# Receiver gathers of a graph network's edge pass issued during the aggregation stage before it

**Profile.** One profiled execution on the slowest core, in us unless ns is written; L12 is line 12 of the kernel. 1 busy time (PEld: TensorE's weight loads), 2 busy tenths in 40 slices (PEclk: granted clock), 3 DMA queues, 4 the chain that ended last, 5 costly groups with the idle time before them and its releaser, 6 DMA issues. The chain is left out here.

```text
span 3210.8 us, 59214 instructions
## 1 busy us (share of the span) xinstructions
PE 2576.5 (80%) x13912; PEld 1849.3 (58%) x13912; DVE 1647.8 (51%) x6063; ACT 1116.2 (35%) x2563; POOL 1700.5 (53%) x1797
## 2 busy tenths in 40 slices
PE   1187888895569999588888888888865699999997
PEld 1166666694468888444444444444444577777765
DVE  5476766626657777312211222221245478888886
ACT  0177777700025555321111111111100154455554
POOL 0377777610012222477777777777700166666666
PEclk6589889855579999799999999999975699999998
DMA  8377777653479999633333333333334566666664
GB/s 329 95 206 210 205 210 207 181 157 104 137 216 317 324 320 318 192 89 89 88 90 91 92 91 90 90 89 87 91 100 137 166 181 199 200 200 199 197 199 138
DMA packets 660906, 539.33 MB, mean 168 GB/s; under 512 B 66095, under 2 KB 560025, under 8 KB 660820
## 3 DMA queue, kind: packets, MB, share of 16 engines
q1 hardware_dynamic: 548436, 360.13, 38.8%
q0 software_dynamic: 61696, 155.10, 16.0%
q10 hardware_dynamic: 50688, 23.09, 2.5%
HBM read 359.72 MB, written 178.34 MB: 168 GB/s over the span
## 5 line engine op out<-in xcount | busy, mean ns | idle before, releaser
L1505 POOL DMA_INDIRECT got<-h,idx_h x784 | 759.9, 969 | 239.3 <-issue 239.3
L793 POOL DMA_INDIRECT xx<-in_x,idx_t x392 | 376.0, 959 | 139.2 <-issue 117.7
L1580 DVE TENSOR_TENSOR mb<-psM,b2B 128x512 f32<-128x512 f32 x98 | 67.8, 692 | 679.0 <-PE psM L1540 679.0
L821 ACT ACTIVATE hh<-xx,nmr,rstd 128x128 f32<-128x128 f32 x784 | 310.9, 479 | 0.3 <-PE psT L908 0.2
L1203 PE MATMUL psAf<-ohf,rowsf 128*128 128x128 f32 x704 | 178.0, 434 | 156.6 <-DMA rowsf<-m_rows 76.8
L1561 ACT ACTIVATE G<-psH,b1c 128x512 f32<-128x512 f32 x196 | 134.7, 687 | 479.2 <-PE psH L1534 479.2
L1734 ACT ACTIVATE z<-v,nmr,rstd 128x128 f32<-128x128 f32 x392 | 161.5, 482 | 308.6 <-DVE nmr L1761 308.6
L1203 PEld LDWEIGHTS psAf<-ohf,rowsf 128*128 128x128 f32 x704 | 155.0, 325 | 179.5 <-issue 127.8
L1523 PE MATMUL psT<-ident,got 128*128 128x128 f32 x784 | 108.7, 283 | 169.7 <-DMA got<-h,idx_h 169.7
L854 DVE BATCH_NORM_STATS2 stat<-xx 128x6 f32<-128x128 f32 x784 | 160.3, 277 | 162.0 <-issue 117.8
L1668 POOL TENSOR_TENSOR y<-z,gammaB 128x512 f32<-128x512 f32 x98 | 124.7, 1273 | 212.6 <-DVE o L1772 129.8
(11 more groups left out here) (269 smaller groups left out, 5237.9 us busy)
## 6 DMA issues: line engine op xcount, KB each, us to landing
pt<-part SPq DMA_DIRECT2D x196, 256.0 KB, 4.5
part<-ztile SPq DMA_DIRECT2D x7, 3584.0 KB
xx<-in_x SPq DMA_DIRECT2D x98, 256.0 KB, 4.8
db<-local_rows SPq DMA_DIRECT2D x98, 256.0 KB
h_rows<-hh SPq DMA_DIRECT2D x98, 256.0 KB, 3.1
rows<-h_rows SPq DMA_DIRECT2D x392, 64.0 KB, 3.3
x<-in_x SPq DMA_DIRECT2D x98, 256.0 KB
x1b<-xo POOLq DMA_DIRECT2D x98, 256.0 KB
```

What stands on the lines that cost most here:

```text
L793: nc.gpsimd.indirect_dma_start(out=xx[g % 8][:, 4 + j, :], out_offset=None, in_=x[:, :], in_offset=bass.IndirectOffsetOnAxis(ap=idx_t[:, g ...
L821: ins = nc.scalar.activation(hh[r4][:, j, :], xx[r4][:, j, :], ACT.Relu, bias=nmr[q][:, j:j + 1], scale=rstd[q][:, j:j + 1])
L1505: nc.gpsimd.indirect_dma_start(out=got[g % 4][:, c, j, :], out_offset=None, in_=h1[:, :], in_offset=bass.IndirectOffsetOnAxis(ap=idx_h[:, ...
```

**Starting point.**

| what | value |
|---|---|
| median of 3 runs | 3220.91 us (3219.15 to 3221.56) |
| profiled execution: its own time / its span | 3212.3 us / 3210.8 us |
| PE busy, share of the span | 2576.5 us (80%) |
| POOL busy | 1700.5 us (53%) |
| DVE busy | 1647.8 us (51%) |
| ACT busy | 1116.2 us (35%) |
| DMA read / written | 359.72 MB / 178.34 MB |

**Computes.**

```
h1 = relu(layernorm(x + aggregated attention messages of layer 0))      # node rows, 50000 x 128
msg_in = concat([h1[src], h1[dst], edge_features])                      # per edge
m = gelu(msg_in @ W1 + b1) @ W2 + b2
agg = segment_sum(m, dst) / max(count, 1)
upd = gelu(concat([h1, agg]) @ U1 + b3) @ U2 + b4
out = x1 + layernorm(upd + h1) * gamma + beta
```

**Patch.** 141 receiver tiles (the first two tiles of even chunks and the first of odd chunks, of the first 94 chunks) are gathered by POOL during the aggregation into buffers of their own. POOL waits for the group of node rows that the last receiver of a pair of chunks needs (`ready`, from the last edge of every second chunk), counted by `l_h` five groups late, so that the stores have landed. The stores of `x1b` and `h1` go from POOL's queue to ACT's. `h1` becomes the first part of the far-part buffer `part1`; layer 1 has a far-part buffer of its own, `part2`, which ACT's queue fills with zeros during the edge pass. TensorE transposes a tile from either buffer, and its loop is written out instead of rolled.

```diff
-        h1 = dram("h1", [NPAD + P, D])
-        part = dram("part", [NB + XT, P, P])
+        part1 = dram("part1", [NB + XT, P, P])
+        part2 = dram("part2", [NB + XT, P, P])
+        h1 = part1[0:NB + 1].rearrange("b p n -> (b p) n")
...
+                    link(nc.vector.tensor_scalar(ready[:, :], last_pair[:, 1::2, 0, 1], 9, None, ALU.arith_shift_right))
+                    link(nc.vector.tensor_scalar(ready[:, :], ready[:, :], float(NQ - 1), 5.0, ALU.min, ALU.add))
...
+        EARLY = 94
...
+        dst0 = [sb_in(early)(f"dst0_{n}", [P, D]) for n in range(EARLY)]
+        dst1 = [sb_in(early)(f"dst1_{n}", [P, D]) for n in range(EARLY // 2)]
...
                 @block.gpsimd
                 def _(pool):
-                    def emit(i, q, live):
-                        g3, q3, _ = before(i, q, 3, 4)
-                        g5, q5, _ = before(i, q, 5, 4)
-                        if live(3):
-                            held(pool, l_new, g3 + 1)
-                            pool.dma_start(x1_g[bass.ds(g3, 1)].rearrange("g p j d -> (g p) j d"), xo[q3][:, :, :]).then_inc(l_st[q3], 16)
-                        if live(5):
-                            held(pool, l_h, g5 + 1)
-                            pool.dma_start(h1_g[bass.ds(g5, 1)].rearrange("g p j d -> (g p) j d"), ho[q5][:, :, :]).then_inc(l_ho[q5], 16)
...
+                    def fetch(tile, g, j):
+                        nc.gpsimd.indirect_dma_start(
+                            out=tile[:, :], out_offset=None, in_=h1[:, :],
+                            in_offset=bass.IndirectOffsetOnAxis(ap=idx_h[:, g, j, 1:2], axis=0)).then_inc(l_early, 16)
+
+                    for n in range(EARLY // 2):
+                        held(pool, l_h, pool.value_load(ready[0:1, n:n + 1], min_val=5, max_val=NQ + 4))
+                        fetch(dst0[2 * n], 2 * n, 0)
+                        fetch(dst1[n], 2 * n, 1)
+                        fetch(dst0[2 * n + 1], 2 * n + 1, 0)
+                    pool.wait_ge(l_early, 16 * (EARLY + EARLY // 2))
...
                 @block.scalar
                 def _(act):
...
                             nc.scalar.activation(std[q3][:, :], mv[q3][:, :, 1], ACT.Sqrt, bias=eps[:, :]).then_inc(l_std, 1)
+                            held(act, l_new, g3 + 1)
+                            act.dma_start(x1_g[bass.ds(g3, 1)].rearrange("g p j d -> (g p) j d"), xo[q3][:, :, :]).then_inc(l_st[q3], 16)
                         if live(0):
                             act.wait_ge(l_agg, g + 1)
                             past(act, l_mm, g - 3)
                             nc.scalar.copy(aT[q][:, :, :], psA[q % 2][:, :, :]).then_inc(l_aT, 1)
+                        if live(5):
+                            held(act, l_h, g5 + 1)
+                            act.dma_start(h1_g[bass.ds(g5, 1)].rearrange("g p j d -> (g p) j d"), ho[q5][:, :, :]).then_inc(l_ho[q5], 16)
...
+                    act.sem_inc(l_h, 5)
...
+                def early_of(g):
+                    return 0 if g >= EARLY else 1 + (g % 2 == 0)
...
-                                for j in range(4):
+                                for j in range(early_of(g) if c else 0, 4):
                                     nc.gpsimd.indirect_dma_start(
                                         out=got[g % 4][:, c, j, :], out_offset=None, in_=h1[:, :],
...
-                                        ins = nc.tensor.transpose(psT[u][c][:, j, :], got[q][:, c, j, :], ident[:, :])
+                                        tile = got[g % 4][:, c, j, :]
+                                        if c == 1 and j < early_of(g):
+                                            tile = (dst1[g // 2] if j else dst0[g])[:, :]
+                                        ins = nc.tensor.transpose(psT[g % 2][c][:, j, :], tile, ident[:, :])
...
                                 nc.scalar.copy(gT[q][:, 0, :], psT[u][0][:, :, :].rearrange("p j e -> p (j e)")).then_inc(m_src, 1)
+                                act.dma_start(part2_z[bass.ds(g, 1)].rearrange("g p n -> (g p) n"), zero4[:, :]).then_inc(m_clear, 16)
```

More of the change, by code:

```diff
@@ L218, in _ @@
                     for c in range(0, NB, 56):
-                        sp.dma_start(part[c:c + 56].rearrange("(g b) x d -> g (b x d)", b=4)
+                        sp.dma_start(part1[c:c + 56].rearrange("(g b) x d -> g (b x d)", b=4)
                                      .rearrange("g (p n) -> p g n", p=P),
@@ L531, in gnn_kernel @@
         inv_t = sb("inv_t", [P, NQ, 4])
+        ready = sb("ready", [1, NQ // 2], I32)
         with ExitStack() as ctx:
@@ L559, in gnn_kernel @@
             psD = ctx.enter_context(nc.psum_tensor("psD", [P, 2], F32))
+            last_pair = sb("last_pair", [1, NQ, 4, 2], I32)
+            t_last = sem("t_last")
+            t_pair = sem("t_pair")
             t_edge = sem("t_edge")
@@ L605, in _ @@
                     sp.dma_start(dst_flat.rearrange("(c t p) o -> c t (p o)", t=4, p=P), rawf[:, 1, :, :]).then_inc(t_dst, 16)
+                    sp.wait_ge(t_last, 1)
+                    sp.dma_start(last_pair[:, :, :, :], idx_t[P - 1:P, :, :, :]).then_inc(t_pair, 16)
                     sp.wait_ge(t_local, 1)
@@ L673, in _ @@
                     link(nc.vector.tensor_copy(idx_t[:, :, :, 0].rearrange("p c t -> p t c"), psI[0][:, :, 0:NQ]))
+                    dve.sem_inc(t_last, 1)
                     dve.wait_ge(t_win, 16 * G7)
@@ L685, in _ @@
                     nc.vector.tensor_tensor(idx_h[:, :, :, :].rearrange("p c t k -> p c (t k)"), h_a[:, :, :], h_b[:, :, :], ALU.add)
+                    dve.wait_ge(t_pair, 16)
+                    link(nc.vector.tensor_scalar(ready[:, :], last_pair[:, 1::2, 0, 1], 9, None, ALU.arith_shift_right))
+                    link(nc.vector.tensor_scalar(ready[:, :], ready[:, :], float(NQ - 1), 5.0, ALU.min, ALU.add))
                     dve.wait_ge(t_row, 1)
@@ L1135, in places_of, with far_sums @@
             return places
-        def far_sums(t, table, weighted):
+        def far_sums(t, table, part, weighted):
             with ExitStack() as ctx:
@@ L1238, in far_sums @@
             end_section()
-        far_sums("1", h_rows, True)
+        far_sums("1", h_rows, part1, True)
+        weights = ExitStack()
+        sb = sb_in(weights)
+        W1s = sb("W1s", [P, 2, HID])
+        W1e = sb("W1e", [DE, HID])
+        W2s = sb("W2s", [P, 2, D])
+        U1s = sb("U1s", [P, 2, HID])
+        U2s = sb("U2s", [P, 2, D])
+        b1c = sb("b1c", [P, 2])
+        b2B = sb("b2B", [P, D])
+        b3c = sb("b3c", [P, 2])
+        b4B = sb("b4B", [P, D])
+        gammaB = sb("gammaB", [P, D])
+        half = sb("half", [P, 4])
+        zero4 = sb("zero4", [P, 4 * P])
+        early = ExitStack()
+        dst0 = [sb_in(early)(f"dst0_{n}", [P, D]) for n in range(EARLY)]
+        dst1 = [sb_in(early)(f"dst1_{n}", [P, D]) for n in range(EARLY // 2)]
         with ExitStack() as ctx:
@@ L1276, in gnn_kernel @@
             l_new = sem("l_new")
+            l_early = sem("l_early")
             l_stat = sem("l_stat")
@@ L1286, in gnn_kernel @@
             h1_g = h1[0:NPAD].rearrange("(g p j) d -> g p j d", j=K, p=P)
-            part_g = part[0:NB].rearrange("(g j) p n -> g p j n", j=K)
+            part_g = part1[0:NB].rearrange("(g j) p n -> g p j n", j=K)
             with nc.Block() as block:
@@ L1355, in emit @@
                         g4, q4, turn4 = before(i, q, 4, 4)
+                        g5, q5, _ = before(i, q, 5, 4)
                         if live(3):
@@ L1371, in _ @@
                     pipelined(act, emit, ITER, 2, 4, REST)
+                    for q in range(4):
+                        act.wait_ge(l_st[q], 16 * (ITER + (q < REST)))
+                        act.wait_ge(l_ho[q], 16 * (ITER + (q < REST)))
+                    act.sem_inc(l_h, 5)
                 @block.vector
@@ L1411, in gnn_kernel @@
         end_section()
-        weights = ExitStack()
         with weights:
[L1420 to L1431, removed]
             ITER, REST = NB // 16, 2
@@ L1449, in gnn_kernel @@
                 m_w = sem("m_w")
-                m_init = sem("m_init")
+                m_zero = sem("m_zero")
+                m_clear = sem("m_clear")
                 m_got = [sem(f"m_got{q}") for q in range(4)]
@@ L1461, in gnn_kernel @@
                 m_st = [sem(f"m_st{q}") for q in range(4)]
+                def early_of(g):
+                    return 0 if g >= EARLY else 1 + (g % 2 == 0)
+                part2_z = part2[0:NB].rearrange("(g b) x d -> g (b x d)", b=4).rearrange("g (p n) -> g p n", p=P)
                 m_g = m_rows[0:EPAD].rearrange("(g j p) d -> g p j d", j=4, p=P)
@@ L1499, in _ @@
                         nc.gpsimd.memset(half[:, :], -0.5)
+                        nc.gpsimd.memset(zero4[:, :], 0.0).then_inc(m_zero, 1)
                         for g in range(NQ):
@@ L1511, in _ @@
                         pe.wait_ge(m_w, 176)
[L1513 to L1519, removed]
```

(27 more changed lines are left out.)

**Predicted.** The prediction took POOL's gathers to bound the edge pass and full DMA engines to limit the aggregation. It summed -130 (edge pass) + 32 (moved gathers) + 10 (stores) = -88 us, about 3130 us, within 3090 to 3175.

**Outcome.** The kernel now needs 4.6% less time.

The kernel after takes 3072.89 us (median of 4 runs, 3068.22 to 3077.86) against 3221.23 us: the ratio is 0.954, with a 95% interval of 0.9522 to 0.9558, so about 148 us came off. Its profiled execution has a span of 3066.5 us, 144.3 us less than before.

A forecast was written before the change was run, and what follows sets the result against it.

The forecast's parts named there:

- That POOL bounds the edge pass and TensorE takes over: Edge pass: POOL issuing gathers is the bound before; with six or seven gathers a chunk POOL runs ahead and PE bounds.
- The size of that gain: Edge pass: about 98 x 8.8 = 864 us instead of 98 x 10.15 = 995 us, so 130 us come off.
- The new pace: Edge pass after the change: PE's chain, transposes to the end of psM, takes 8.8 us a chunk.
- The old pace: Edge pass before the change: eight gathers on POOL make a chunk of about 10.15 us.
- The aggregation: Aggregation: full DMA engines make the moved gathers cost 32 us and the stores' change of queue another 10 us or so.
- The early gathers: Aggregation: 141 moved gathers bring 9.2 MB at the hardware queue's 285 GB/s, 32 us more.
- The stores' own loss: Aggregation: stores leave the software queue's 388 GB/s; a rate part of the way to the hardware queue's costs 10 us or so.
- That ACT would stall the aggregation: Aggregation: ACT's stores into full queues take a group from 3.75 to over 5.1 us, ending near 3235 us; chance of slower 0.05.
- The end of the aggregation: End of the aggregation: the last early gathers are released a few groups before the end, so the drain costs some microseconds.
- The zero writes hide: Edge pass: the new zero writes, 25.7 MB, meet DMA engines a third busy and should hide.

**Why the direction was right and the size wrong.**

The main cause of the gain is that the edge pass makes 643 gathers instead of 784, so that POOL no longer sets its pace and TensorE does: 98 chunks of 8.59 us instead of 10.19. The edge pass fell from 1020.3 to 861.9 us. With all 784 gathers put back and the rest of the change kept, it took 1020.8 us; with 47 further gathers taken out, it stayed at 861.6 us; with one matrix product of each chunk left out, it fell to 835.1 us.

The prediction said 3130 us, between 3090 and 3175, that is, 88 us less. The time was 3073 us, 148 us less. Step by step:

- **That POOL bounds the edge pass and TensorE takes over: right.** Where POOL is the bound, the pass is its gathers at 1.27 us and some 20 us of start and end: 999.2 + 21 us for 784, and 874.5 + 22 us for 690 in a kernel with 94 early tiles. With TensorE as the bound it is 98 x 8.59 = 842 us and 20 us more.
- **The size of that gain: the step that failed most, 130 us forecast, 158 us measured.** The new pace was read as 8.8 us, from the start of a chunk's transposes to the listed end of its last product (the group of 16 matmuls begins at 2007.83 us and is listed with 2.05 us). That end is not when the engine is free for the next work. Back to back, the next transposes begin 1815.82 - 1813.93 = 1.89 us after that group began, and the transposes themselves take 0.87 us to the next product, not 0.93. These two make up the 0.2 us a chunk. The kernel before already showed that a listed end is not a pace: its transposes, at 2001.07 us, are listed with 1.09 us, and the next product begins at 2002.00 us, 0.93 us after them (the line below). The old pace was also read a little short, 10.15 us from one chunk, where eight gathers of (759.9 + 239.3) / 784 = 1.274 us give 10.19. So 1.60 us a chunk came off instead of 1.33, and 98 x 0.27 us is 26 of the 28 us. (98 x 8.8 is also 862 us, not the 864 of the prediction's sum.) The pace after was measured with TensorE's loop written out; the rolled loop with TensorE as the bound was not run, so whether it would reach 8.59 us is open. The Trainium skill, "Trainium Kernel Development and Optimization", Performance Expectations, warns that matmul busy time is a bad measure of how close a kernel is to its roofline, since matmuls are pipelined. The trace agrees: 2.05 us listed, 1.89 us taken.

```profile
2002.00 1.02 PE L1532 MATMUL psH<-gT,W1s 128*128 128x512 f32 x2
```

- **The aggregation: too dear, 42 us forecast, 27 us measured.** The early gathers were priced at 32 us, by taking a DMA share of 1.00 as a full pipe and one queue's 285 GB/s as their rate. They cost about 12 us: the aggregation took 418.4 us with the stores moved alone, and 430.6 us with the 141 gathers beside them. The cost grew with their number, 8 us for 94 gathers and 19 us for 188. The rate was nearly right: in the time that its own packets took, the gathers' queue moved 5.85 MB / (7.0% of 300 us) = 279 GB/s. The ceiling was wrong: the shares of the queues add up to 104% with the gathers, and the core moved 324 GB/s from 1000 to 1300 us instead of 309, at a share of 1.05 instead of 0.99. So a share of 1.00 was no limit on bytes. The stores' own loss was put at 10 us and was 15: on ACT's queue alone they made the kernel 0.42% slower (3227.41 us). Their rate fell from 390 to 364 GB/s, part of the way as the prediction supposed; for the 51.4 MB of stores (196 of 256 KB) that is an estimated 9 us, and the other 6 were not explained.
- **That ACT would stall the aggregation: it did not.** The prediction's way to end slower was a group of more than 5.1 us. A group took 4.4 us, against 4.1 us before (the prediction's 3.75 us is too short; it fits a stage counted from 960 us, while its first copy starts at 922.2).
- **The end of the aggregation: forecast to cost a few microseconds, gained 8.** The gap between the last node rows and the first gather fell from 12.5 to 4.4 us, with the stores moved alone too. The sum had no term for it. POOL's last store of the kernel before was issued at 1326 us, and the next stage began at 1337 us although the bytes had landed by 1328. After the change POOL's last early gather is issued at 1346.5 us, 9 us before ACT's last store (1355.7 us), so a delay of that length ends under ACT's tail. With 188 early gathers POOL stopped later, and the gap was 8.3 us.
- **The zero writes hide: right.** TensorE had no idle time from 1400 to 2200 us with them, and with all 784 gathers put back beside them the edge pass took 1020.8 us against 1020.3 before.
- **What remains.** The stages behind the edge pass took 7.8 us less, and those ahead of the aggregation 3.3 us more. Of the 7.8 us, 5.1 lie in layer 1's aggregation: from its first to its last product with `U1` it took 639.8 and 639.1 us in the two kernels without the new buffers, and 634.7 to 635.7 us in the five with them. Which part of the change does this was not tried. The rest is within the scatter between executions: up to the aggregation, three kernels with the same instructions there took 922.2, 923.0 and 925.5 us, and from the edge pass's end to layer 1's first such product the five kernels with the new buffers took 182.3 to 191.4 us.

Of the 56 us by which the traces' difference exceeds the forecast, 28 are the edge pass, 15 the aggregation, 8 the gap, and 5 the stages around them. The time fell below the range for two reasons above all: one listed chunk was taken for the pace of a saturated engine, and a DMA share of 1.00 for a full pipe. That the time went down as forecast was no luck: the bound and the engine that takes over were named rightly.

**What to carry to other kernels.**

When work is taken off the engine that bounds a stage, the gain ends where the next engine's floor begins, and that floor is the spacing of the same instructions where they run back to back, not the listed span of one round after which the engine waits. A busy share of 1.00 of the DMA engines does not mean that further bytes cost their full time: here 9.2 MB cost 12 us, little more than a third of what the share suggested. A change of queue that looks like a side effect should be run alone: here it cost 15 us in one stage and gave 8 back at the barrier.

**What the runs showed of the hardware that was not expected.**

- Where POOL's DMA is the last thing that a stage waits for, the next stage starts about 10 us later, with no bytes moving for most of it. In the kernel before (L54 is the barrier between stages):

```profile
1326.00 0.54 POOL L1344 DMA_DIRECT2D h<-ho  x1 [0.86 <-ACT ho L1368]
1336.95 0.37 SPq L1467 DMA_DIRECT2D W1s<-in_W  x1
1336.96 0.10 POOL L1499 MEMSET half<- 128x4 f32 x1 [10.42 <-POOLq L54]
```

The core's traffic from 1326 to 1337 us, in 40 slices of 0.275 us, ends in the seventh, at 1327.9 us:

```profile
GB/s 402 119 0 0 417 402 134 0 0 0 0 0 0 0 0 0 0 0 0 0 0 0 0 0 0 0 0 0 0 0 0 0 0 0 0 0 0 0 0 0
```

With 188 early gathers the last of them was issued late, and the same delay came back:

```profile
1354.58 0.94 POOL L1369 DMA_INDIRECT dst<-part,idx_h  x1 [0.30 <-issue]
1365.61 0.10 POOL L1533 MEMSET half<- 128x4 f32 x1 [10.09 <-POOLq L54]
```

Where POOL had issued nothing in the stage, with the stores alone moved to ACT's queue, the next one began 3.2 us after ACT's last store:

```profile
1342.88 0.34 ACTq L1353 DMA_DIRECT2D h<-ho  x1
1346.10 0.37 SPq L1460 DMA_DIRECT2D W1s<-in_W  x1
1346.11 0.10 POOL L1492 MEMSET half<- 128x4 f32 x1 [604.63 <-POOLq L54]
```

What the 10 us are made of was not tried.

- The aggregation moved 322 GB/s with its stores on POOL's queue beside SP's loads, 309 with the same stores on ACT's queue, and 324 when gathers from POOL came as a third queue. The Trainium skill, "DMA: Bandwidth & Descriptors", Issuing engines are not separate DMA queues, says that DMAs of all three engines run on the same 16 DMA engines and interleave. The shares near 1 agree with that, but the bytes moved still differed by up to 5% with the queues in use, and the store queue's own rate was 390 GB/s from POOL and 364 from ACT.
- With TensorE waiting up to 3.0 us for rows, in the kernel without the `W1e` product, its granted clock was 0.94 from 1600 to 2000 us, so the lower of its two levels (1.2 and 2.4 GHz) was granted for part of it. In the kernel before it waited too, for at most 1.8 us at a time from 1500 to 2300 us, and kept 1.00 from 1700 to 2300.

```profile
1600.00:2000.00 400.00, 326.25 (x1548) 216.15 (x1546) 99.52 (x146) 94.33 (x145) 304.61 (x314) 0.94 0.44 131
```
